# A fused LoRA layer and paged attention: a step's work in another order on four engines

## The diff under test

On ScalarE the squares of the queries go from between exp 1 and exp 2 to behind exp 3 (two of them at the end of the step; in step 6 all four, behind the weight copies), and write their unused output elsewhere. On VectorE the second reciprocal comes after maxima 2 and 3, and the fourth before the last part of the queries' rotation. On GpSimd the scale is made in two parts: for keys at the end of a step, for queries at the start of the next; the gather goes ahead of the normalisations. The splits are dealt out anew: GpSimd takes two chunks of `wo`, VectorE does chunk 2 of `wqkv` at the end of step 6 and chunk 3 in step 7, and ScalarE's copies are spread. In step 6 TensorE makes the projection of keys and values before scores 2 and 3. In the prologue two gathers are issued sooner.

```diff
+        squares_0 = [rot2[:, h * D:(h + 1) * D] for h in range(1 + REP)]
+        squares = [b_all[:, h * D:(h + 1) * D] for h in range(REP)] + [h_all[:]]
...
+                    if b == B - 2:
+                        project_kv(bn)
                     scores(s, b, 2)
                     scores(s, b, 3)
-                    if project_next:
+                    if project_next and b != B - 2:
                         project_kv(bn)
                     if finish_before:
-                        if b == 0:
-                            pe.wait_ge(wo_lo_ready, g * REP)
-                        elif b == 1:
-                            pe.wait_ge(wo_lo_ready, (g + 1) * REP)
+                        if b == 1:
+                            pe.wait_ge(wo_lo_pool, (g + 1) * HALF_O)
+                            pe.wait_ge(wo_lo_dve, (g + 1) * HALF_O)
                         pe.wait_ge(o_lo, s)
...
-            def square_q(a, b):
+            def square_q(a, b, hs, junk):
 
                 act.wait_ge(q_copied, a + 1)
-                for h in range(REP):
-                    nc.scalar.activation(rot2[:, h * D:(h + 1) * D], qk[:, h * D:(h + 1) * D], ACT.Square,
-                                         accum_out=ss[:, b % 2, h:h + 1]).then_inc(sq_ready, 1)
+                for h in hs:
+                    nc.scalar.activation(junk[h], qk[:, h * D:(h + 1) * D], ACT.Square,
+                                         accum_out=ss[:, b % 2, h:h + 1]).then_inc(sq_q_ready, 1)
 
             def copy_kv(a, b):
 
                 act.wait_ge(projkv_done, a + 1)
                 nc.scalar.activation(qk[:, QW:QW + D], ps_r[:, PROJ_KV, 0:D], ACT.Copy).then_inc(k_copied, 1)
                 nc.scalar.activation(v_hi[:, b % 2, CT], ps_r[:, PROJ_KV, D:2 * D], ACT.Copy).then_inc(vnew_hi, 1)
+
+            def square_k(a, b, junk):
                 act.wait_ge(k_copied, a + 1)
-                nc.scalar.activation(rot2[:, QW:QW + D], qk[:, QW:QW + D], ACT.Square,
-                                     accum_out=ss[:, b % 2, REP:REP + 1]).then_inc(sq_ready, 1)
+                nc.scalar.activation(junk[REP], qk[:, QW:QW + D], ACT.Square,
+                                     accum_out=ss[:, b % 2, REP:REP + 1]).then_inc(sq_k_ready, 1)
...
-                        split_wo(g, (2, 3))
+                        split_wo(g, (3,))
                     exp(s, b, 0)
                     if project_next:
                         cache_hi(s + 1, bn)
                     exp(s, b, 1)
                     if project_next:
                         copy_q(s + 1)
-                        square_q(s + 1, bn)
                     exp(s, b, 2)
                     exp(s, b, 3)
                     if project_next:
+                        if first and b == 0:
+                            act.wait_ge(lin_done, B)
                         copy_kv(s + 1, bn)
-                    if b == B - 2 and not last:
-                        split_wqkv(g + 1, (0, 1))
+                        square_k(s + 1, bn, squares)
+                        if b == B - 2:
+                            split_wqkv(g + 1, (0,), last)
+                        else:
+                            square_q(s + 1, bn, (0, 1), squares)
                     split_p(s, 0)
                     split_p(s, 1)
                     split_p(s, 2)
                         split_q(s + 1)
                     if first and b == 0:
                         split_x1(B - 1)
+                    if b == B - 2:
+                        split_wqkv(g + 1, (1,), last)
                     split_p(s, 4)
                     if project_next:
                         split_k(s + 1, bn)
                     if b == 0:
                         if not first:
                             act.wait_ge(proj_out_done, s)
-                        split_wo(g, (0, 1))
-                    if b == B - 2 and not last:
-                        split_wqkv(g + 1, (2, 3))
+                        split_wo(g, (0, 1, 2))
+                    if b == B - 2:
+                        split_wqkv(g + 1, (2, 3), last)
+                        square_q(s + 1, bn, (0, 1), squares)
+                    if project_next:
+                        square_q(s + 1, bn, (2, 3), squares)
...
-                dve.wait_ge(sq_ready, a * (1 + REP) + REP)
+                dve.wait_ge(q_copied, a + 1)
+                if a == 0:
+                    dve.wait_ge(sq_q_ready, REP)
+                if a:
+                    dve.wait_ge(qrot_ready, a)
...
                     maximum(s, b, 0)
                     if finish_before:
                         split_o(s - 1)
+                    if b == B - 1 and not last:
+                        split_wqkv(g + 1, (3,))
                     if project_next:
                         transpose_cache(s + 1, bn)
                     maximum(s, b, 1)
                     inverse(s, 0)
                     if b == 1:
-                        split_wo(g, (2, 3))
+                        split_wo(g, (3,))
                     if project_next:
                         cache_lo(s + 1, bn)
-                    inverse(s, 1)
                     maximum(s, b, 2)
                     maximum(s, b, 3)
+                    inverse(s, 1)
                     if project_next:
                         rope_q2(s + 1, bn)
                     inverse(s, 2)
+                    inverse(s, 3)
                     if project_next:
                         rope_q3(s + 1)
-                    inverse(s, 3)
-                    if project_next:
                         split_vnew(s + 1, bn)
                         rope_k(s + 1, bn)
                     if finish_before:
                     if project_next:
                         split_k(s + 1, bn)
                     if b == 0:
-                        split_wo(g, (0, 1))
+                        split_wo(g, (2,))
                     if b == B - 2 and not last:
-                        split_wqkv(g + 1)
+                        split_wqkv(g + 1, (2,))
...
-            def rms_of(a, b):
-
-                pool.wait_ge(sq_ready, (a + 1) * (1 + REP))
-                q.tensor_scalar(ssb[:], ss[:, b % 2], D * EPS, 1.0, ALU.add, ALU.mult).then_inc(ss_biased, 1)
-                pool.wait_ge(ss_biased, a + 1)
-                q.tensor_tensor(rs[:, b % 2], ssb[:], minus_half[:], ALU.pow).then_inc(rs_ready, 1)
+            def rms_q(a, b):
+
+                pool.wait_ge(sq_q_ready, (a + 1) * REP)
+                q.tensor_scalar(ssb[:, 0:REP], ss[:, b % 2, 0:REP], D * EPS, 1.0, ALU.add, ALU.mult).then_inc(ss_q_biased, 1)
+                pool.wait_ge(ss_q_biased, a + 1)
+                q.tensor_tensor(rs[:, b % 2, 0:REP], ssb[:, 0:REP], minus_half[:, 0:REP], ALU.pow).then_inc(rs_q_ready, 1)
+
+            def rms_k(a, b):
+
+                pool.wait_ge(sq_k_ready, a + 1)
+                q.tensor_scalar(ssb[:, REP:REP + 1], ss[:, b % 2, REP:REP + 1], D * EPS, 1.0, ALU.add, ALU.mult).then_inc(ss_k_biased, 1)
+                pool.wait_ge(ss_k_biased, a + 1)
+                q.tensor_tensor(rs[:, b % 2, REP:REP + 1], ssb[:, REP:REP + 1], minus_half[:, REP:REP + 1], ALU.pow).then_inc(rs_k_ready, 1)
                 pool.wait_ge(k_roped, a + 1)
-                pool.wait_ge(rs_ready, a + 1)
+                pool.wait_ge(rs_k_ready, a + 1)
                 q.tensor_scalar(rot[:, QW:QW + D], rot[:, QW:QW + D], rs[:, b % 2, REP:REP + 1], 1.0,
                                 ALU.mult, ALU.mult).then_inc(krot_ready, 1)
+
+            def split_wo(g):
+                for h in range(HALF_O):
+                    pool.wait_ge(wo_hi_ready, g * REP + h + 1)
+                    q.tensor_tensor(wo_lo[:, h], wo_raw[:, h], wo_hi[:, h].bitcast(F32), ALU.subtract).then_inc(wo_lo_pool, 1)
...
+            pool.wait_ge(h_done, EARLY + 2)
+            pool.wait_ge(xTlo_ready, EARLY + 2)
+            gather(1)
             rope_tables((cos_k, sin_k), kw_t, minus_w_t[:, 1])
             split_v(0, 0)
+            pool.wait_ge(vc_ready, 2)
+            pool.wait_ge(k_out[0], 16)
+            gather(2)
             gather_B(6)
             rope_q1(0, 0)
             pool.wait_ge(angles_ready, 1)
-            rms_of(0, 0)
-            pool.wait_ge(lin_done, EARLY + 2)
-            gather(1)
+            rms_k(0, 0)
+            rms_q(0, 0)
             gather_B(7)
-            pool.wait_ge(k_out[0], 16)
-            pool.wait_ge(vc_ready, 2)
-            gather(2)
 
             def group(g, first, last):
                 for b in range(B):
                     project_next = not (last and b == B - 1)
                     gather_next = not (last and b >= B - 3)
                     bn = (b + 1) % B
+                    if s:
+                        rms_q(s, b)
                     if project_next:
                         if not (first and b == 0):
                             pool.wait_ge(pv_done, s * NT)
                         split_v(s + 1, bn)
-                    normalise(s, 0)
-                    normalise(s, 1)
```

(50 more changed lines are left out.)

## The computation

```python
# layer 0: a linear layer with a LoRA adapter for each of 8 batches; x is (8, 128, 512)
x = x + x @ W.T + b + ((x @ A[adapter]) @ Bm[adapter]) * 2
# layer 1: paged attention, 32 query heads, 8 key heads, D = 128, 512 cached keys + 128 new ones
q = rope(rmsnorm(x @ Wq.T, q_norm_w)); k = rope(rmsnorm(x @ Wk.T, k_norm_w)); v = x @ Wv.T
k_all = concat([k_cache[block_table], k]); v_all = concat([v_cache[block_table], v])
scores = where(valid, q @ k_all.T / sqrt(D), -1e30)
x = x + (softmax(scores) @ v_all) @ Wo.T
```

## Where the time went without the edit

| | before |
|---|---|
| median of 3 runs | 1194.64 us (1194.11 to 1194.77) |
| the profiled execution | 1198.26 us, span 1196.2 us |
| TensorE matmul busy | 1145.3 us (96%) |
| VectorE busy | 998.0 us (83%) |
| ScalarE busy | 750.7 us (63%) |
| GpSimd busy | 690.5 us (58%) |
| 0 to 89.5 us (prologue) | TensorE busy 69.84 us, granted clock 0.89 |
| 89.5 to 1182.5 us (the steps) | TensorE busy 1067.11 us, granted clock 1.00 |
| 1182.5 to 1196.2 us (tail) | TensorE busy 8.35 us |

### Its profile

How to read it: one execution, slowest core, us unless ns; L and a number is a source line. 1 busy time by engine, 2 the same in 40 slices (tenths; PEclk the granted TensorE clock), 3 DMA queues, 4 the chain that set the end, 5 groups by cost and what they waited for, 6 DMA issues and landing times.

```text
span 1196.2 us, 19654 instructions
## 1 busy us (share of the span) xinstructions
PE 1145.3 (96%) x6608; PEld 990.3 (83%) x6608; DVE 998.0 (83%) x2372; ACT 750.7 (63%) x2017; POOL 690.5 (58%) x758
## 2 busy tenths in 40 slices
PE   6889999999999999999999999999999999999997
PEld 4568888888888888888888888888888888888886
DVE  6868888888889788888898887898888888988875
ACT  3346567656667666665676566676666656765663
POOL 6655557456566557555574555656575555745551
PEclk9889999999999999999999999999999999999999
DMA  6244322332224322322223322243224322222210
GB/s 214 84 115 122 91 71 56 112 99 62 53 63 123 91 60 63 115 66 85 71 62 106 98 69 47 63 123 97 54 63 115 78 73 71 62 54 63 71 54 27
DMA packets 185660, 97.75 MB, mean 82 GB/s; under 512 B 138324, under 2 KB 171348, under 8 KB 183512
## 3 DMA queue, kind: packets, MB, share of 16 engines
q1 hardware_dynamic: 175688, 62.15, 20.4%
q0 software_dynamic: 9728, 34.08, 9.1%
q10 hardware_dynamic: 144, 0.26, 0.1%
HBM read 77.60 MB, written 18.87 MB: 81 GB/s over the span
## 4 chain that ended last, share of the span: by engine, by line
PE 35%; POOL 29%; DVE 24%; issue 7%; DMA 2%; ACT 1%; SPq 0%; DVEq 0%; POOLq 0%; ACTq 0%
POOL prob L955 17%; PE ps_s L434 10%; DVE prob L831 8%; POOL rot L971 6%; PE ps_o L277 6%; PE ps_o L279 6%; PE ps_o L278 6%; POOL kv_raw L937 6%; DVE k_turned L811 5%; DVE oT_lo L688 4%; PE ps_r L403 2%; DVE pT_lo L688 2%; DVE wqkv_lo L688 2%; PE ps_s L279 1%; PE ps_s L277 1%
## 5 line engine op out<-in xcount | busy, mean ns | idle before, releaser
L955 POOL TENSOR_SCALAR prob<-prob,inv_sum 128x640 f32<-128x640 f32 x256 | 237.3, 932 | 196.5 <-DVE inv_sum L842 192.7
L584 ACT ACTIVATE prob<-prob,neg_max,rs 128x640 f32<-128x640 f32 x256 | 234.7, 918 | 119.5 <-DVE neg_max L837 119.5
L831 DVE CUSTOM_DVE_ANT_0 prob<-ps_s,mask 128x640 f32<-128x640 f32 x256 | 207.6, 811 | 117.2 <-PE ps_s L279 117.1
L593 ACT ACTIVATE pT_hi<-ps_s 128x512 fp32r<-128x512 f32 x256 | 139.3, 599 | 115.0 <-PE ps_s L434 114.6
L434 PE MATMUL ps_s<-eye,prob 128*128 128x128 f32 x1280 | 177.8, 276 | 25.3 <-POOL prob L955 25.1
L434 PEld LDWEIGHTS ps_s<-eye,prob 128*128 128x128 f32 x1280 | 147.0, 140 | 61.1 <-POOL prob L955 43.2
L948 POOL TENSOR_SCALAR v_hi<-kv_raw 128x512 fp32r<-128x512 f32 x64 | 41.6, 651 | 235.9 <-PE ps_o L279 234.6
L277 PE MATMUL ps_r<-wqkv_hi,x1T_hi 128*128 128x512 f32 (+1 forms) x512 | 174.6, 341 | 0.0
L278 PE MATMUL ps_r<-wqkv_lo,x1T_hi 128*128 128x512 f32 (+1 forms) x512 | 174.3, 340 | 0.0
L279 PE MATMUL ps_r<-wqkv_hi,x1T_lo 128*128 128x512 f32 (+1 forms) x512 | 173.7, 339 | 0.0
L688 DVE TENSOR_TENSOR pT_lo<-ps_s,pT_hi 128x512 fp32r<-128x512 f32 x256 | 164.3, 683 | 4.2 <-ACT pT_hi L593 2.1
(11 more groups left out here) (160 smaller groups left out, 2733.8 us busy)
## 6 DMA issues: line engine op xcount, KB each, us to landing
k_bounce<-kv_raw SPq DMA_DIRECT2D x64, 256.0 KB, 2.6
k_blocks<-k_bounce SPq DMA_DIRECT2D x256, 64.0 KB, 2.4
wqkv_raw<-wqkv SPq DMA_DIRECT2D x8, 1536.0 KB, 7.6
wo_raw<-wo SPq DMA_DIRECT2D x8, 1024.0 KB, 5.7
out<-acc SPq DMA_DIRECT2D x8, 256.0 KB, 2.7
wo_raw<-WT SPq DMA_DIRECT2D x4, 256.0 KB, 4.5
acc<-x SPq DMA_DIRECT2D x1, 1024.0 KB, 5.4
kv_raw<-kv,idx POOLq DMA_INDIRECT x64, 4.4
```

Of the source, the lines that this page charges most:

```text
L584: nc.scalar.activation(prob[:, h], prob[:, h], ACT.Exp, scale=rs[:, b % 2, h:h + 1], bias=neg_max[:, h:h + 1], accum_out=row_sum[:, h:h + ...
L593: nc.scalar.activation(pT_tiles[t][0], ps_s[:, t % 4], ACT.Copy).then_inc(p_hi, 1)
L831: v.tensor_tensor_reduce(out=prob[:, h].rearrange("p (a n) -> p a n", a=2), in0=ps_s[:, 2 * (h % 2):2 * (h % 2) + 2, 0:NH], in1=mask[:, b] ...
L955: q.tensor_scalar(prob[:, h], prob[:, h], inv_sum[:, h:h + 1], 1.0, ALU.mult, ALU.mult).then_inc(prob_ready, 1)
```

## Expected

TensorE was taken to bound the kernel between prologue and tail; 1194.6 us, minus 30 us for ordinary steps and step 1, plus 13 us for the last steps, gave about 1178 us, range 1167 to 1194.

## Timing with the edit

The edit cost 1.7% of the run time.

The changed kernel takes 1215.76 us (median of 4 runs, 1215.16 to 1216.17), the kernel before 1194.7 us in the same comparison. The ratio is 1.0173, 95% interval 1.0156 to 1.0191: slower by 21 us. The span of the profiled execution grew from 1196.2 to 1213.3 us, by 17.1 us; the profiled execution of before was itself 3.6 us above its median.

The account below looks back on a forecast made before the run.

Parts of the forecast that it names:

- the last normalisation would end 0.8 us sooner: In an ordinary step's softmax chain, the reordering ends the last normalisation about 0.8 us sooner, more than the 0.37 us loss.
- TensorE's own new order in step 6 costs nothing: In step 6 of each group, projection ahead of scores 2 and 3: the prediction's sum has no term for it.
- an ordinary step loses 0.37 us at the transposes, and all of it comes back, 24 us: TensorE's waits at the transposes and in the pipeline: some 0.37 us per step recovered, 64 x 0.37 = 24 us.
- moving one split of `wo` off VectorE makes step 1 shorter, 6 us in eight groups: Step 1, ahead of the third maximum: one of two weight splits moves away, some 0.8 us in each of eight groups.
- in step 7 late scales and the fourth weight split make TensorE stand 1.8 us, 13 us in seven groups: Last step of seven groups: late query scales and VectorE's fourth split make TensorE stand about 1.8 us, 13 us in all.
- the prologue may move a few us: In the prologue: time may move a few us either way; not counted in the sum.

## Looking back

### Why the prediction was wrong

The forecast was 1178 us, faster; the kernel takes 1215.76 us, slower by 21 us. The largest single cause of the outcome is a part of the change that the forecast did not price: in step 6 of each group TensorE makes the projection of keys and values ahead of scores 2 and 3. With that alone undone the changed kernel took 1204.56 us, 11.2 us less, and that alone put into the kernel before made it 1202.77 instead of 1196.68 us. The rest is the squares behind the weight copies and the new deal of the weight splits among the engines, against small gains: with these two undone as well it took 1193.75 us.

Two steps of the forecast failed: that the last normalisation would end 0.8 us sooner (it ended 0.11 us sooner, so that an ordinary step gained 0.11 us and not 0.37 us), and that TensorE's own new order in step 6 costs nothing (it cost 1.4 us in each of eight groups). One by one:

- *Forecast: an ordinary step loses 0.37 us at the transposes, and all of it comes back, 24 us.* The loss was there in that size: from the first transpose to the next work it took 2.19 us, where sixteen transposes at the pace of the last thirteen would take about 1.8 us (an estimate). But it did not come back. The idle time before the fourth transpose went from 0.22 to 0.11 us, and an ordinary step from 17.20 to 17.09 us; 39 of them give about 4 us.
- *Forecast: the last normalisation ends 0.8 us sooner.* This is the step that failed in the sum of the gains. Counted from the step's first scores it ended 11.19 us into the step before (546.52 to 557.71) and 11.08 us in the changed one (533.68 to 544.76), 0.11 us sooner, and the step fell by just that. The 0.8 us are there at the third exp, which begins 6.75 us into the step instead of 7.56 us; they are lost on GpSimd. Three normalisations now stand behind its part of the rotation, since the second one waits for a reciprocal that comes after the fourth maximum, and they take 3.20 us together; before, two took 1.67 us behind the gather of 1.10 us. The two engines stretch each other: the first of the two took 0.81 us before and takes 1.22 us beside VectorE's work now, and with GpSimd's work shifted so that the normalisations ran 2.77 us back to back, VectorE's add of 0.69 us took 2.57 us. The Trainium skill, in "SBUF — State Buffer", section "Who interferes with whom", says that a VectorE instruction with two inputs in SBUF contends with a GpSimd instruction that reads SBUF, that what they contend for is an exclusive lock, and that the order of issue decides which of them is blocked. The add has both inputs in SBUF. Where it began behind a normalisation (528.50 against 527.75) it took 2.57 us and ended 0.55 us after the last of them; where it began ahead of one (542.55 against 542.68) it took 0.69 us and the normalisation 1.22 us. Both fit the rule in kind; the trace shows the stretching, not the lock, and the order of these starts does not explain why the long add was not let in between two normalisations.
- *Forecast: moving one split of `wo` off VectorE makes step 1 shorter, 6 us in eight groups.* It grew from 18.43 to 19.33 us. The splits did not vanish: two of them went to GpSimd ahead of the power, 3.01 us, so the scale, and with it the first maximum, came 2.59 us after VectorE was free, and TensorE stood 0.92 us. Moving them behind the power made the kernel 6 us slower still. With the splits dealt out as before (and the projection and the squares moved back too) step 1 was 18.71 us, and the 0.28 us above the kernel before are what the new order of the rest costs.
- *Forecast: in step 7 late scales and the fourth weight split make TensorE stand 1.8 us, 13 us in seven groups.* This held in kind and nearly in size: TensorE waited 1.21 us for the split, and the step grew by 1.54 us, 11 us in all. Squares ahead of the copies gave back 0.54 us of a step, the split back in step 6 another 0.49 us; about 0.5 us stay with the new order, in which the first maximum of the step still waited 0.93 us for the power.
- *Forecast: the prologue may move a few us.* It was the step behind it, the very first, that shrank, by 6.3 us. The keys' transfer no longer had to be waited for (3.92 us before), TensorE stood 3 us less, and its granted clock did not fall to 0.50 (1.2 GHz) for 6 us as it had behind that idle time. This part is worth keeping, though it was not run alone.
- *What was not forecast at all: step 6.* The forecast put this line of the diff at nothing. The projection's four groups of matmuls take 1.43 us ahead of scores 2, and no wait of TensorE stands where they were put; the cost appears later, as 0.80 and 0.53 us at the transposes. The chain from the scores by maximum, exp and normalisation to the transposes had next to no slack in the new order: a projection of 1.43 us ahead of it made the step 1.4 us longer. In the old order it made it 0.91 us longer, where the third exp stood behind the squares in any case.

With the projection and the deal as before and the squares first, the kernel takes 1193.75 us, 0.2% less than the kernel before (1196.68 us). Its traced execution shows where the gains go: the first step gives 6.3 us, the last one with the tail 1.4 us and 47 ordinary ones 5 us; steps 1 and 7 take back 8 x 0.28 + 7 x 0.51 = 6 us, and a few single steps 3 us more. The largest of these, the second step, took 20.48 us instead of 18.7 us: from 100.4 to 103.8 us the granted clock was 0.50 (1.2 GHz), just behind two waits of TensorE of 0.89 and 0.53 us. The same two waits came in the other steps 1, and no fall of the clock with them.

What stays open: why the clock fell behind some of these waits and not behind others, why in three more steps the last normalisation ended 0.25 to 0.5 us later than in the rest, and what the new order would give with the power where it was, which was not tried.

### What to carry to other kernels

Where a busy engine feeds a chain that returns to it, work that is put ahead of the chain's input can cost its whole duration, even though the engine never idles there (here 1.4 us of 1.43 us in one order, 0.91 us in the other); price every line of the diff that changes the order of the bounding engine first. Follow a gain to the last instruction of the chain before it is counted: here the third exp began 0.8 us sooner and the last normalisation ended 0.11 us sooner, and the step followed the normalisation. Work that is moved off a full engine is not gone: look at what stands behind it in its new queue, here a power of 1 us that the next step's first maximum needed.

### What was not expected of the hardware

A normalisation of 128x640 on GpSimd took 0.81 and 0.89 us in an ordinary step where two stood behind a gather, and 1.14, 1.22 and 0.88 us where three stood beside VectorE's rotations (0.932 us on the mean before, 1.110 changed), with the same instruction and shape. VectorE's add of 128x512 took 0.69, 0.85 or 2.57 us by what GpSimd did in the same stretch.
